# Four graph-attention layers on eight cores: the call lists, PSUM banks and SBUF pages in another order

**Profile.** The page is one execution under the profiler, slowest core; times in us unless marked ns, Lnnn a source line. Parts: engine busy times, 40 slices in busy tenths (PEclk is TensorE's granted clock), DMA queues, the critical chain, the costliest instruction groups (busy, mean ns, idle before and its releaser), DMA issues.

```text
span 322.0 us, 7548 instructions; the slowest of 8 cores (320.5 to 322.1 us)
## 1 busy us (share of the span) xinstructions
PE 313.3 (97%) x2502; PEld 293.5 (91%) x2502; DVE 276.8 (86%) x759; ACT 266.4 (83%) x776; POOL 103.7 (32%) x144
## 2 busy tenths in 40 slices
...
## 3 DMA queue, kind: packets, MB, share of 16 engines
...
## 4 chain that ended last, share of the span: by engine, by line
PE 70%; DVE 4%; ACT 3%; issue 2%; POOL 1%; DVEq 0%; ACTq 0%
PE bank L408 13%; PE bank L409 13%; PE bank L410 13%; PE bank L419 10%; PE bank L605 4%; PE bank L625 3%; PE bank L526 3%; PE bank L638 2%; PE bank L675 2%; PE bank L688 2%; PE bank L561 2%; PE bank L591 1%; PE bank L505 1%; PE bank L446 1%; ACT page L777 1%
## 5 line engine op out<-in xcount | busy, mean ns | idle before, releaser
L1338 POOL TENSOR_TENSOR page<-page,stat 128x512 f32<-128x512 f32 x30 | 31.7, 1057 | 69.2 <-DVE stat L1165 44.0
L838 ACT ACTIVATE page<-page,stat 128x128 f32<-128x128 f32 x128 | 50.0, 406 | 2.6 <-DVE stat L1160 2.4
L419 PE MATMUL bank<-ident,page 128*128 128x128 f32 x336 | 48.6, 274 | 0.4 <-DVE page L1022 0.3
L419 PEld LDWEIGHTS bank<-ident,page 128*128 128x128 f32 x336 | 38.2, 141 | 3.9 <-issue 1.1
L408 PE MATMUL bank<-page_f32r,mlp_w_hi 128*128 128x256 f32 x128 | 38.5, 301 | 2.7 <-DVE page_f32r L1038 2.7
L409 PE MATMUL bank<-page_f32r,mlp_w_hi 128*128 128x256 f32 x128 | 36.5, 285 | 0.0
L410 PE MATMUL bank<-page_f32r,mlp_w_lo 128*128 128x256 f32 x128 | 36.4, 284 | 0.0
L1022 DVE TENSOR_SCALAR page<-x,stat 128x256 f32<-128x256 f32 x64 | 24.6, 427 | 10.1 <-POOL stat L1313 9.9
L1311 POOL TENSOR_TENSOR stat<-stat,eps_t 128x2 f32<-128x2 f32 x32 | 10.0, 313 | 64.6 <-DVE stat L1017 64.6
L1328 POOL TENSOR_TENSOR page<-page,stat 128x256 f32<-128x256 f32 x16 | 10.4, 648 | 59.1 <-DVE stat L1073 59.1
L408 PEld LDWEIGHTS bank<-page_f32r,mlp_w_hi 128*128 128x128 f32 x128 | 24.7, 193 | 3.5 <-DVE page_f32r L1038 2.9
...
## 6 DMA issues: line engine op xcount, KB each, us to landing
...
```

The costliest lines, as they stand in the source:

```text
L419: last = nc.tensor.transpose(psum[:, i * P:(i + 1) * P], s, ident[:, :])
L838: last = nc.scalar.activation(z[:, h * N:(h + 1) * N], z[:, h * N:(h + 1) * N], ACT.Exp, bias=row_max(u)[:, g * HEADS + h:g * HEADS + h + ...
L1338: nc.gpsimd.tensor_tensor(z, z, spread(row_inv(u)[:, g * HEADS:(g + 1) * HEADS]), ALU.mult).then_inc(S[f"b{l}_norm"], 1)
```

**Old kernel.**

| what | value |
|---|---|
| time, median of 3 runs | 324.13 us (323.05 to 325.71) |
| time of the profiled execution, slowest core's span | 323.98 us, 322.1 us |
| span of the eight cores | 320.5 to 322.1 us |
| PE busy | 313.3 us (97%), 2502 matmuls |
| DVE busy | 276.8 us (86%) |
| ACT busy | 266.4 us (83%) |
| POOL busy | 103.7 us (32%) |

**Computes.**

```python
def _layernorm(x, axis=-1, eps=1e-5):
    m = jnp.mean(x, axis=axis, keepdims=True)
    v = jnp.var(x, axis=axis, keepdims=True)
    return (x - m) / jnp.sqrt(v + eps)
...
def _gat(inp, adj_mask, W, a):                       # layer 0, twice
    h = jnp.matmul(inp, W)
    f1 = jnp.matmul(h, a[:F_, 0]); f2 = jnp.matmul(h, a[F_:, 0])
    e = jax.nn.leaky_relu(f1[:, :, None] + f2[:, None, :], 0.2)
    if adj_mask is not None: e = jnp.where(adj_mask[None, :, :] > 0, e, NEG_INF)
    return jax.nn.elu(jnp.einsum('bij,bjf->bif', jax.nn.softmax(e, axis=2), h))
...
# L0: out = relu(x @ mlp1_w + b); out = elu(_gat(out, None, W_fc, a_fc)) + out
#     out = relu(out @ mlp2_w + b); relu(elu(_gat(out, adj, W_hand, a_hand)) + out)
# L1: four heads of masked graph attention over x @ W, then elu
# L2: four heads of masked q/k/v attention, then the output projection
# L3: e = leaky_relu((x @ W1) @ (x @ W2).T); relu(softmax(masked e) @ (x @ W3))
for L in (L0, L1, L2, L3):                           # x is 128 graphs x 128 nodes x 256
    h = jnp.maximum(_layernorm(x, axis=-1), 0.0)
    x = x + L(h, adj, ...)
return x
```

**Patch.** All lists are written anew: the order of calls on TensorE, ScalarE, VectorE and GpSimd, the order in which PSUM banks and SBUF pages pass from tile to tile, and the assignment of tiles to them. The order was computed with a model in which a VectorE pass and a GpSimd pass hold each other. The calls themselves, their number and their shapes are the same, and so are the DMA issues and their order. The two row pairs of layer 1, which the units used in turn, become one that all eight units use; the first stays allocated and unused. The page count stays 53. The lists are long; their beginnings and ends are shown, and GpSimd's whole.

```diff
@@ -14,90 +14,88 @@
 BANK_JOBS = (
-    "xt:0:0 h1:0:1 v1:0:0 p1:1:0 v1:1:1 xt:6:0 s1:4:0 m1:6:0 v1:4:0 1p:1:0 1v:1:0 m1:7:1 2q:1:0 1f:3:0 h2:4:0 h1:6:1 1s:3:1 2s:2:0 "
-    "1x:4:0 v1:6:0 p2:5:0 y0:5:0 3x:1:0 y0:6:0 1p:5:1 s2:7:0 3h:1:0 2x:5:0 1p:6:1 2s:5:1 2q:6:0 2p:5:0 3s:3:0 2y:5:0 2q:7:0 2h:7:0 "
-    "2v:7:0 3h:6:0 3s:7:0 3y:7:0",
...
+    "h1:0:0 h1:1:0 v1:0:0 v1:1:1 s2:1:0 h1:4:0 m1:5:1 p1:4:0 v1:4:1 1p:1:1 v2:3:0 2q:1:0 h1:6:0 1s:3:0 s1:6:0 m2:5:0 h2:5:0 2p:2:1 1p:4:1 p1:7:0 "
+    "3x:1:0 2v:3:0 2p:4:0 1s:6:0 y0:7:0 1f:7:0 2q:6:0 3x:4:0 1p:7:1 2y:5:0 2h:7:0 2v:7:0 3s:6:0 3h:7:0 3y:6:0",
...
 PAGE_TILES = (
-    "adj:0:0 gin:0:0 gin:1:1 gin:2:1 bxn:0:1 bpt1:1:1 hd:0:1 bpt2:1:0 bq:3:0 jk:6:3 vv:4:0 bpt2:5:0 cin:7:0",
-    "w:0:0 o1:2:0 amid:5:0 bmid:4:3 ah:6:1 bE:4:0 ah2:7:0 cin:4:1",
...
+    "adj:0:0 amid:3:0 jk:1:2 ah:5:0 ah:6:1 e:7:1 vv:4:0 bz2:5:0 cin:7:1",
+    "w:0:0 axn:1:0 ain:4:0 e:3:1 jk:2:3 amid:5:2 ah2:4:0 cin:0:0 hd:3:1 ah2:7:0 cxn:4:0 bE:7:0",
...
 ROW_PAIRS = (
-    "brow:0:0 brow:2:0 brow:4:0 brow:6:0",
-    "brow:1:0 brow:3:0 brow:5:0 brow:7:0",
+    "",
+    "brow:0:0 brow:1:0 brow:2:0 brow:3:0 brow:4:0 brow:5:0 brow:6:0 brow:7:0",
 )
...
-                warm(0, 0); warm(0, 1); xt(0); warm(0, 2); m1(0, 0); m1(0, 1); xt(1); m1(1, 0); m1(1, 1); h1(0, 0); xt(2); h1(0, 1); h1(1, 0)
-                xt(3); s1(0); m1(2, 0); h1(1, 1); p(0, 0); m1(2, 1); v1(0, 0); v1(0, 1); s1(1); m1(3, 0); m1(3, 1); h1(2, 0); xt(4); fold(0, 0)
-                m2(0, 0); p(1, 0); m2(0, 1); v1(1, 0); h1(2, 1); h2(0); xt(5); v1(1, 1); h1(3, 0); s2(0); s1(2); h1(3, 1); p(0, 1); m2(1, 0)
-                v2(0); m2(1, 1); s1(3); m1(4, 0); xt(6); y0(0); p(2, 0); h2(1); p(3, 0); v1(2, 0); v1(2, 1); v1(3, 0); bx(0, 1); s2(1); v1(3, 1)
...
-                y_l2(6); qk(7, "2k"); qk(7, "2q"); p_c(2); x_c(5); s_l2(7); nodes(7, 2); g_c(5); h_c(4); h_c(5); bp(7, 2, 0); bp(7, 2, 1); y_c(1)
-                v_l2(7); s_c(5); x_c(6); y_l2(7); p_c(3); y_c(2); g_c(6); h_c(6); x_c(7); p_c(4); s_c(6); p_c(5); g_c(7); y_c(3); s_c(7); h_c(7)
-                y_c(4); p_c(6); y_c(5); p_c(7); y_c(6); y_c(7)
+                warm(0, 0); warm(0, 1); xt(0); warm(0, 2); m1(0, 0); xt(1); m1(0, 1); m1(1, 0); m1(1, 1); h1(0, 0); h1(0, 1); h1(1, 0); s1(0); xt(2)
+                h1(1, 1); m1(2, 0); xt(3); p(0, 0); m1(2, 1); xt(4); v1(0, 0); v1(0, 1); s1(1); m1(3, 0); m1(3, 1); fold(0, 0); h1(2, 0); m2(0, 0)
+                p(1, 0); m2(0, 1); v1(1, 0); v1(1, 1); h1(2, 1); h2(0); h1(3, 0); s1(2); s2(0); xt(5); h1(3, 1); p(0, 1); m2(1, 0); v2(0); m2(1, 1)
+                s1(3); m1(4, 0); p(2, 0); y0(0); xt(6); h2(1); p(3, 0); v1(2, 0); v1(2, 1); v1(3, 0); bx(0, 1); v1(3, 1); s2(1); m1(4, 1); f_l1(0)
...
+                bp(6, 2, 0); bp(6, 2, 1); y_l2(5); v_l2(6); s_c(4); bx(7, 2); y_l2(6); qk(7, "2k"); qk(7, "2q"); x_c(5); p_c(1); s_l2(7)
+                nodes(7, 2); g_c(5); h_c(4); h_c(5); bp(7, 2, 0); bp(7, 2, 1); y_c(1); v_l2(7); p_c(2); x_c(6); s_c(5); y_l2(7); g_c(6); h_c(6)
+                y_c(2); x_c(7); p_c(3); p_c(4); p_c(5); s_c(6); g_c(7); y_c(3); s_c(7); y_c(4); p_c(6); h_c(7); y_c(5); p_c(7); y_c(6); y_c(7)
 
             @block.scalar
...
-                zero_folds(0); row_consts(0); a_stats(0); a_normalise(0); weight_lo(0, 0); xt_lo(0); weight_lo(0, 1); a_stats(1); a_normalise(1)
-                weight_lo(0, 2); weight_lo(0, 3); xt_lo(1); m1_lo(0, 0); a_stats(2); m1_lo(0, 1); weight_lo(0, 4); a_normalise(2); m1_lo(1, 0)
-                weight_lo(0, 5); a_stats(3); weight_lo(0, 6); m1_lo(1, 1); xt_lo(2); dots(0, 0, 0); a_normalise(3); a_stats(4); dots(0, 0, 1)
...
-                inverse_c(2); heads_lo(6); bx_lo(7, 2); c_stats(5); c_normalise(5); x_c_lo(5); b_mask2(7, 0); b_max2(7, 0); b_mask2(7, 1)
-                less_max_c(3); b_max2(7, 1); b_inverse(7, 2, 0); b_divide(7, 2, 0); y_l2(6); b_inverse(7, 2, 1); b_divide(7, 2, 1); less_max_c(4); v_bias(7); c_stats(6); y_c(1)
-                c_normalise(6); inverse_c(3); heads_lo(7); inverse_c(4); x_c_lo(6); y_l2(7); c_stats(7); less_max_c(5); c_normalise(7)
-                inverse_c(5); x_c_lo(7); less_max_c(6); y_c(2); y_c(3); less_max_c(7); inverse_c(6); inverse_c(7); c_divide(7); y_c(4); y_c(5); y_c(6); y_c(7)
+                zero_folds(0); row_consts(0); a_stats(0); a_normalise(0); weight_lo(0, 0); xt_lo(0); a_stats(1); weight_lo(0, 1); a_normalise(1)
+                weight_lo(0, 2); xt_lo(1); m1_lo(0, 0); m1_lo(0, 1); weight_lo(0, 3); weight_lo(0, 4); weight_lo(0, 5); a_stats(2); a_stats(3)
+                m1_lo(1, 0); m1_lo(1, 1); a_normalise(2); weight_lo(0, 6); weight_lo(0, 7); dots(0, 0, 0); dots(0, 0, 1); a_stats(4); xt_lo(2)
...
+                less_max_c(4); c_normalise(5); x_c_lo(5); b_mask2(7, 0); b_max2(7, 0); b_mask2(7, 1); y_l2(6); b_max2(7, 1); b_inverse(7, 2, 0)
+                inverse_c(3); c_stats(6); b_divide(7, 2, 0); b_inverse(7, 2, 1); b_divide(7, 2, 1); v_bias(7); c_normalise(6); inverse_c(4)
+                heads_lo(7); x_c_lo(6); y_c(1); y_l2(7); c_stats(7); less_max_c(5); c_normalise(7); inverse_c(5); x_c_lo(7); y_c(2); less_max_c(6)
+                inverse_c(6); y_c(3); less_max_c(7); inverse_c(7); c_divide(7); y_c(4); y_c(5); y_c(6); y_c(7)
 
             @block.gpsimd
...
                 a_rstd(0); a_rstd(1); a_rstd(2); a_rstd(3); a_rstd(4); norm(0, 0); a_rstd(5); norm(1, 0); a_rstd(6); a_rstd(7); norm(0, 1)
-                norm(2, 0); norm(3, 0); b_rstd(0, 1); norm(1, 1); b_norm(0, 1, 0); b_rstd(1, 1); b_norm(0, 1, 1); norm(2, 1); b_rstd(0, 2)
-                norm(4, 0); b_norm(1, 1, 0); b_norm(1, 1, 1); norm(3, 1); b_rstd(2, 1); b_norm(0, 2, 0); b_rstd(1, 2); b_norm(0, 2, 1)
-                out_bias(0); b_rstd(3, 1); norm(5, 0); b_norm(2, 1, 0); b_norm(2, 1, 1); rstd_c(0); b_norm(1, 2, 0); norm(4, 1); b_rstd(2, 2)
-                b_norm(1, 2, 1); b_rstd(4, 1); norm(6, 0); b_norm(3, 1, 0); b_norm(3, 1, 1); c_whole(0); b_norm(2, 2, 0); b_rstd(3, 2)
-                b_norm(2, 2, 1); out_bias(1); out_bias(2); norm(5, 1); rstd_c(1); out_bias(3); b_norm(4, 1, 0); b_norm(4, 1, 1); norm(7, 0)
-                b_rstd(5, 1); norm_c(0); b_norm(3, 2, 0); b_norm(3, 2, 1); b_rstd(4, 2); norm(6, 1); rstd_c(2); out_bias(4); b_norm(5, 1, 0)
-                c_whole(1); b_norm(5, 1, 1); b_rstd(6, 1); b_norm(4, 2, 0); b_norm(4, 2, 1); rstd_c(3); norm(7, 1); b_rstd(5, 2); out_bias(5)
-                b_norm(6, 1, 0); b_norm(6, 1, 1); c_whole(2); b_rstd(7, 1); rstd_c(4); b_rstd(6, 2); b_norm(5, 2, 0); b_norm(5, 2, 1); c_whole(3)
-                b_norm(7, 1, 0); b_norm(7, 1, 1); b_norm(6, 2, 0); out_bias(6); c_whole(4); b_norm(6, 2, 1); norm_c(1); b_rstd(7, 2); rstd_c(5)
-                norm_c(2); c_whole(5); out_bias(7); rstd_c(6); norm_c(3); norm_c(4); c_whole(6); rstd_c(7)
-                norm_c(5); c_whole(7); norm_c(6)
+                norm(2, 0); norm(3, 0); b_rstd(0, 1); norm(1, 1); b_rstd(1, 1); b_norm(0, 1, 0); b_norm(0, 1, 1); norm(2, 1); b_rstd(0, 2)
+                norm(4, 0); out_bias(0); b_norm(1, 1, 0); norm(3, 1); b_norm(1, 1, 1); b_rstd(2, 1); b_norm(0, 2, 0); b_rstd(1, 2); b_norm(0, 2, 1)
+                b_rstd(3, 1); norm(5, 0); b_norm(2, 1, 0); b_norm(2, 1, 1); b_norm(1, 2, 0); norm(4, 1); rstd_c(0); b_rstd(2, 2); b_norm(1, 2, 1)
+                out_bias(1); b_rstd(4, 1); b_norm(3, 1, 0); b_norm(3, 1, 1); norm(6, 0); b_norm(2, 2, 0); b_rstd(3, 2); b_norm(2, 2, 1); norm(5, 1)
+                c_whole(0); out_bias(2); out_bias(3); rstd_c(1); b_norm(4, 1, 0); b_norm(4, 1, 1); norm(7, 0); b_rstd(5, 1); b_norm(3, 2, 0)
+                b_norm(3, 2, 1); b_rstd(4, 2); rstd_c(2); norm(6, 1); c_whole(1); norm_c(0); b_norm(5, 1, 0); b_norm(5, 1, 1); b_rstd(6, 1)
+                b_norm(4, 2, 0); b_norm(4, 2, 1); out_bias(4); norm(7, 1); b_rstd(5, 2); c_whole(2); rstd_c(3); b_norm(6, 1, 0); b_norm(6, 1, 1)
+                b_rstd(7, 1); rstd_c(4); b_rstd(6, 2); b_norm(5, 2, 0); out_bias(5); out_bias(6); c_whole(3); b_norm(5, 2, 1); b_norm(7, 1, 0)
+                b_norm(7, 1, 1); c_whole(4); b_norm(6, 2, 0); b_norm(6, 2, 1); b_rstd(7, 2); norm_c(1); norm_c(2); rstd_c(5); rstd_c(6); out_bias(7)
+                c_whole(5); norm_c(3); norm_c(4); c_whole(6); rstd_c(7); norm_c(5); c_whole(7); norm_c(6)
```

More of the change, by code:

```diff
@@ L703, in _ @@
-                bp(3, 1, 0); p(6, 0); bx(4, 1); nodes(2, 2); v_l2(1); bp(3, 1, 1); f_l1(4); h2(5); v_l1(3); v1(6, 0); h1(7, 1); v1(6, 1)
-                s_l1(4, 0); g_c(0); s2(5); s_l1(4, 1); bp(2, 2, 0); bx(3, 2); y_l2(1); bp(2, 2, 1); s1(7); s_c(0); qk(3, "2k"); qk(3, "2q")
-                v_l2(2); p(5, 1); s_l2(3); v2(5); nodes(4, 1); nodes(3, 2); m2(6, 0); y0(5); bp(4, 1, 0); bp(4, 1, 1); p(7, 0); y_l2(2); v_l1(4)
-                x_c(1); bx(5, 1); m2(6, 1); v1(7, 0); h_c(0); f_l1(5); v1(7, 1); bx(4, 2); bp(3, 2, 0); h2(6); qk(4, "2k"); s_l1(5, 0)
@@ new lines, in _ @@
+                s1(3); m1(4, 0); p(2, 0); y0(0); xt(6); h2(1); p(3, 0); v1(2, 0); v1(2, 1); v1(3, 0); bx(0, 1); v1(3, 1); s2(1); m1(4, 1); f_l1(0)
```

(96 more changed lines are left out.)

104 lines of the change are left out of this document (34 added, 70 removed), and 139 rows, old and new, of tables (BANK_JOBS, PAGE_TILES).

**Estimate beforehand.** The prediction took TensorE to bound the kernel. From 324.1 us it took 2.5 us (1.5 in the middle, 1 at the end, nothing at the start), giving 321.6 us, 8 times in 10 between 317.5 and 325.5.

**Effect.** The edit cost 1.1% of the run time.

The kernel after takes 328.45 us (median of 4 runs; 323.90 us before in the same comparison, 4 runs). The ratio is 1.0107, with a 95% interval of 1.0062 to 1.0151: about 1% slower. In the profiled executions the median core spans 325.65 us against 321.0 us.

What follows compares the result with a forecast made beforehand.

Steps and rivals of the forecast that it cites:

- only thin stretches can be won: Whole kernel: no matmul, pass or byte goes away, so only time when TensorE's queue is thin can be won.
- about 290 us of work stand in 322: Whole kernel: matmuls counted at 109 ns each, plus some 21 us for 192 wide ones, make about 290 us.
- some 32 us are thin: Time beyond TensorE's work: opening some 13 us, end 4 to 7, roughly 12 thinly spread, above all in 60:140.
- the forecast saw 12: Middle, above all 60:140: roughly 12 us thinly spread where the chain leaves TensorE for GpSimd and VectorE.
- 1.5 us in the middle: Middle: of the 12 us thinly spread, the moved GpSimd normalisations were given a gain of 1.5 us.
- 1 us at the end: End stage: the last GpSimd and VectorE work of layer 3, interleaved anew, was given a gain of 1 us.
- nothing from the start: Opening, some 13 us: no gain, since the lists change order but the weights land as before.
- the shared row pair and the new pages cost little: Layer 1 row buffers, all eight units: little cost, since each fill stands behind the scores of the unit before.
- The way to the slower side that the forecast named: Shared row pair and new pages: fills wait for late readers, 0.6 us times eight, giving 327 us; slower by over 1%: 0.13.

**Why the prediction was wrong.**

**Outcome.** The forecast was 321.6 us, a gain of 2.5 us; measured were 328.45 us against 323.90 us before, 1.0107 of it (1.0062 to 1.0151), and above the stated range. The chance for slower by over 1% had been put at 0.13.

**The main cause.** In the new order GpSimd's passes cost TensorE about 3 us that they did not cost in the old one. With GpSimd's 53 softmax normalisations and 8 bias additions cut to an eighth of their columns, and the lists left as they are, the old order took 324.66 us (no change: 0.9984 of the kernel before, 0.9957 to 1.0012), but the new one came down from 328.45 to 325.98 us. Their distance fell from 4.5 to 1.3 us by the medians and from 1.1% to 0.5% by the ratios. The time that TensorE lost between its matmuls (its gaps, the distance from start to start beyond the usual) fell from 17.3 to 13.9 us in the new order and from 12.5 to 12.2 us in the old one. It works in two ways. First, a VectorE pass that reads two tensors from SBUF, or scales one there, and begins inside a wide GpSimd pass is held until that pass is nearly over: such holds sum to 3.7 us in the old order and 7.5 us in the new one, and VectorE, at 86% busy, is what TensorE waits for. Second, GpSimd's own queue stands between VectorE's statistics and TensorE's transposes. With two neighbouring calls exchanged on VectorE and two on GpSimd, so as to take two holds apart, TensorE's gaps of 0.52 and 0.23 us behind one of them vanished; behind the other the hold moved to a later pass and the gap of 0.79 us stayed. With a reciprocal root on GpSimd moved ahead of a normalisation, a gap of 0.86 us vanished, while the holds stayed at 7.5 us. All these exchanges together took 327.07 us, though the interval of its ratio (1.0048 to 1.0097) overlaps with that of the new kernel. How the 3 us divide between holds and GpSimd's queue was not measured beyond these swaps. My reading of the gaps that went with the cut passes gives about 2.1 us to holds (0.73, 0.75 in two gaps, and 0.65 in two early ones) and 1.4 us to the queue (0.86 and 0.31, and 0.23 in parts of two others).

**Step: TensorE bounds the kernel, nothing is taken away, so only thin stretches can be won.** Right, and it explains why the order alone can move the time. The new kernel has the same 2502 matmuls, and its 4.5 us are matched by gaps between matmuls that grew from 12.5 to 17.3 us, at a granted clock of 1.00 in both.

**Step: about 290 us of work stand in 322, so some 32 us are thin.** Mis-sized, and this is the first thing that failed. It was reckoned with 109 ns for each matmul, the mean of the fullest stretch, and that stretch is full of 128-column transposes (0.109 us from start to start) and of pairs of matmuls that run side by side. From start to start a 256-column matmul takes 0.117 us and a 512-column one 0.234 us. These rows of the kernel before show one of each:

```profile
158.77 0.28 PE L408 MATMUL bank<-l_w_hi,page_f32r 128*128 128x256 f32 x1
158.89 0.28 PE L409 MATMUL bank<-l_w_lo,page_f32r 128*128 128x256 f32 x1
...
160.52 0.40 PE L410 MATMUL bank<-fc_w_hi,page_f32r 128*128 128x512 f32 x1
160.75 0.39 PE L408 MATMUL bank<-fc_w_hi,page_f32r 128*128 128x512 f32 x1
```

With the usual spacing of each kind of call the list holds some 305 us, not 290 (TensorE works from 1.8 to 318.6 us, less the gaps of 12.5 us). The gaps were 12.5 us in all, of which 5.7 us stand in the first 20 us and only about 5 us between 20 and 290 us, where the forecast saw 12. So there was little to win and much to lose, and the odds should have been put the other way.

**Step: a reorder wins 1.5 us in the middle and 1 us at the end.** In the middle the sign was wrong: from 140 to 220 us the old order issued 671 matmuls and the new one 648. At the end nothing came: over the last 259 matmuls the gaps are about 2.0 us in both kernels. The forecast named a GpSimd pass of 1.04 us on the chain as what a reorder can uncover or hide, and chose hide with nothing to show for it. The trace of before could have given the price of uncovering. There a VectorE pass that takes 0.67 us elsewhere took 1.18 us when it began inside such a GpSimd pass (in the new order such passes take up to 1.43 us):

```profile
111.18 1.04 POOL L1338 TENSOR_TENSOR page<-page,stat 128x512 f32<-128x512 f32 x1 [4.15 <-DVE stat L1165]
...
111.59 1.18 DVE L958 TENSOR_TENSOR o_w_lo<-page,o_w_hi 128x512 fp32r<-128x512 f32 x1
...
113.30 0.67 DVE L958 TENSOR_TENSOR h_w_lo<-page,h_w_hi 128x512 fp32r<-128x512 f32 x1
```

**Step: nothing from the start.** The sum held by luck, because two changes cancelled: TensorE's gaps in the first 20 us fell from 5.7 to 4.3 us, and those from 20 to 40 us rose from none to 1.7 us. In the latter, VectorE's dot products of the first unit stand behind two weight splits, and TensorE waits at 27 us (kernel after):

```profile
23.47 1.28 DVE L954 TENSOR_TENSOR mlp_w_lo<-page,mlp_w_hi 128x512 fp32r<-128x512 f32 x2
24.67 0.68 DVE L1059 SCALAR_TENSOR_TENSOR page<-page,fc_a 128x512 f32<-128x512 f32 x1
...
27.43 0.43 PE L503 MATMUL bank<-ident,stat 128*128 128x128 f32 x2 [0.45 <-DVE page L1059]
```

This gap of 0.75 us stayed with the passes cut. It belongs to the 1.3 us that GpSimd does not explain. Here a worse place in VectorE's list is plain from the rows; for the rest of the 1.3 us (a gap near 0.5 us at 65 us, one of 0.45 us at 165 us, and others) no run tells VectorE's list from pages and banks.

**Step: the shared row pair and the new pages cost little; if the time came out slower, they would be the reason.** The second half failed: putting the old pages and row pairs under the new lists did not bring the loss back but made the kernel slower still, 333.32 us, and the new waits of TensorE are nearly all for VectorE's results. What the new pages, the shared row pair and the new bank order cost is not known apart; with GpSimd's passes cut, 1.3 us by the medians and 1.7 us by the gaps remained of the loss, so together they can hardly cost more than that. The way to the slower side that the forecast named, eight fills that wait 0.6 us each, thus ended near the measured time by luck: 327 us (its terms add up to 326.4 us with the gains and 328.9 us without), for another reason than the one it gave.
